# Expert stage of a vision tower: gathers issued one slot further ahead, row transposes behind the gate/up products, four output buffers, weights five slots ahead

### Which function is being tuned?

```python
scores = sqrt(softplus(flat @ router_w.T))
_, idx = top_k(scores + expert_bias, 4)          # 32 experts, 4 per token
topv = take_along_axis(scores, idx, 1); topv = topv / (topv.sum(1) + 1e-20)
probs = zeros((T, 32)).at[arange(T)[:, None], idx].set(topv)
for e in range(32):
    g = clip(flat @ wg[e].T, -7, 7)              # 512 -> 256
    u = clip(flat @ wu[e].T, -7, 7)
    out += probs[:, e:e+1] * ((silu(g) * u) @ wd[e].T)   # 256 -> 512
out = h + out + shared_expert(flat)
```

### What does the change do?

- GpSimd: the order in a slot's turn was scatter s, gather s+5, share and row index, wait for the landing of s. It is now scatter s, share and row index, gather s+6, wait for the landing of s. A gather goes into the buffer that slot s+2 leaves.
- TensorE: the row transposes of slot s+2 stood at the head of turn s; they now stand between the second half of gate/up of s+1 and the down product of s. The register load of the weight address is ahead of the waits.
- `ys` has four buffers and `sent` starts at 4.
- Weights: eight buffers, requested five slots ahead, with up to four in flight (was one slot ahead, four buffers).

```diff
-NS = SLOTS + 5
-WBUF = 4
+NS = SLOTS + 6
+WBUF = 8
+AHEAD = 5
...
-        ys = [sb(f"ys{n}", [128, DM]) for n in range(2)]
+        ys = [sb(f"ys{n}", [128, DM]) for n in range(UN)]
...
-        W_SEED, TX_SEED, GU_SEED, TA_SEED, Y_SEED, SENT_SEED = 4, 2, 1, 1, 2, 2
+        W_SEED, TX_SEED, GU_SEED, TA_SEED, Y_SEED, SENT_SEED = 4, 2, 1, 1, 2, UN
...
-                load(0, 0)
+                for slot in range(AHEAD):
+                    if slot >= UN:
+                        sp.wait_ge(w_ready[slot % UN], 16)
+                        sp.sem_inc(sp_turn, 1)
+                    load(slot, slot)
...
                             sp.wait_ge(y_full, it * UN + n - 2 + W_SEED)
                             sp.sem_inc(sp_turn, 1)
-                            load(it * UN + n + 1, n + 1)
-
-                            sp.wait_ge(w_ready[n % 2], (it * (UN // 2) + n // 2) * 16 + 16)
+                            sp.wait_ge(w_ready[(n + AHEAD) % UN], (it + (n + AHEAD) // UN - 1) * 16 + 16)
                             sp.sem_inc(sp_turn, 1)
+                            load(it * UN + n + AHEAD, n + AHEAD)
...
-                            pe.wait_ge(gathered[(n + 2) % 4], (it + (n + 2) // 4) * 16 + 16)
-                            transpose_rows(n + 2, s + 4)
-
-                            pe.wait_ge(w_ready[(n + 1) % 2], (it * (UN // 2) + (n + 1) // 2) * 16 + 16)
+                            nxt = weights(s + 1)
+                            pe.wait_ge(w_ready[(n + 1) % UN], (it + (n + 1) // UN) * 16 + 16)
                             pe.wait_ge(gu_taken, s + 1)
-                            nxt = weights(s + 1)
+                            pe.wait_ge(tx_taken, s + 4)
                             gate_up(n + 1, nxt, range(KC // 2))
...
                             gate_up(n + 1, nxt, range(KC // 2, KC))
+                            pe.wait_ge(gathered[(n + 2) % 4], (it + (n + 2) // 4) * 16 + 16)
+                            transpose_rows(n + 2, s + 4)
                             pe.wait_ge(ta_taken, s + 2)
...
-                            pool.wait_ge(tx_taken, s + 2 + TX_SEED)
-                            pool.wait_ge(share_ready, s + 2)
-                            pool.sem_inc(pool_turn, 1)
-                            gather(s + 5, n + 1, s + 5)
                             pool.wait_ge(gathered[(n + 2) % 4], (it + (n + 2) // 4) * 16 + 16)
                             pool.sem_inc(pool_turn, 1)
                             take_share(s + 2, n + 2)
                             take_rows_index(s + 1, n + 1)
+                            pool.wait_ge(tx_taken, s + 3 + TX_SEED)
+                            pool.wait_ge(share_ready, s + 3)
+                            pool.sem_inc(pool_turn, 1)
+                            gather(s + 6, n + 2, s + 6)
 
                             pool.wait_ge(scattered[n % 2], (it * (UN // 2) + n // 2) * 16 + 16)
```

More of the change, by code:

```diff
@@ L1353, in expert_stage @@
     WCOLS = KC * 2 * FF + FC * DM
-    assert UN == WBUF and SLOTS % UN == 0
+    assert SLOTS % UN == 0 and WBUF >= AHEAD + 3
     with ExitStack() as ctx:
@@ L1376, in expert_stage @@
         ident_ready = sem("ident_ready")
-        w_ready = [sem(f"w_ready{n}") for n in range(2)]
+        w_ready = [sem(f"w_ready{n}") for n in range(UN)]
         gathered = [sem(f"gathered{n}") for n in range(4)]
@@ L1411, in load @@
                                  T["wexp"][bass.ds(expert, 1), :, :].rearrange("o p n -> p (o n)"),
-                                 cond=first).then_inc(w_ready[n % 2], 16)
-                load(0, 0)
+                                 cond=first).then_inc(w_ready[n % UN], 16)
+                for slot in range(AHEAD):
[3 more added lines that the diff above has]
+                    load(slot, slot)
                 sp.sem_inc(y_full, W_SEED)
@@ L1421, in _ @@
                             sp.sem_inc(sp_turn, 1)
-                            load(it * UN + n + 1, n + 1)
-                            sp.wait_ge(w_ready[n % 2], (it * (UN // 2) + n // 2) * 16 + 16)
+                            sp.wait_ge(w_ready[(n + AHEAD) % UN], (it + (n + AHEAD) // UN - 1) * 16 + 16)
                             sp.sem_inc(sp_turn, 1)
-                sp.wait_ge(w_ready[0], turns(sp) * (16 * UN // 2) + 16)
-                sp.sem_inc(sp_turn, 1)
+                            load(it * UN + n + AHEAD, n + AHEAD)
+                for n in range(UN):
+                    sp.wait_ge(w_ready[n], turns(sp) * 16 + (32 if n < AHEAD - UN else 16))
+                    sp.sem_inc(sp_turn, 1)
             @block.tensor
@@ L1505, in _ @@
                             act.wait_ge(share_ready, s + 1)
-                            A.activation(ys[n % 2][:], yb[n % 2][:], ACT.Copy, scale=share[:, n:n + 1]).then_inc(y_ready, 1)
+                            A.activation(ys[n][:], yb[n % 2][:], ACT.Copy, scale=share[:, n:n + 1]).then_inc(y_ready, 1)
             @block.vector
@@ L1552, in _ @@
                     gather(n, n, n)
-                for n in range(2):
-                    pool.wait_ge(gathered[n], 16)
-                    take_share(n, n)
+                pool.wait_ge(gathered[0], 16)
+                take_share(0, 0)
                 pool.wait_ge(tx_taken, 1 + TX_SEED)
@@ L1558, in _ @@
                 gather(4, 0, 4)
+                pool.wait_ge(gathered[1], 16)
+                take_share(1, 1)
                 take_rows_index(0, 0)
+                pool.wait_ge(tx_taken, 2 + TX_SEED)
+                pool.wait_ge(share_ready, 2)
+                gather(5, 1, 5)
                 with pool.Fori(0, ITERS) as it:
@@ L1566, in _ @@
                             pool.sem_inc(pool_turn, 1)
-                            P.indirect_dma_start(T["acc"], bass.IndirectOffsetOnAxis(ap=sidx[n % 2][:], axis=0), ys[n % 2][:],
+                            P.indirect_dma_start(T["acc"], bass.IndirectOffsetOnAxis(ap=sidx[n % 2][:], axis=0), ys[n][:],
                                                  None, compute_op=ALU.add).then_inc(scattered[n % 2], 16)
-                            pool.wait_ge(tx_taken, s + 2 + TX_SEED)
-                            pool.wait_ge(share_ready, s + 2)
-                            pool.sem_inc(pool_turn, 1)
-                            gather(s + 5, n + 1, s + 5)
                             pool.wait_ge(gathered[(n + 2) % 4], (it + (n + 2) // 4) * 16 + 16)
@@ L1582, in _ @@
                 for n in range(4):
-                    pool.wait_ge(gathered[n], last * 16 + (32 if n == 0 else 16))
+                    pool.wait_ge(gathered[n], last * 16 + (32 if n < 2 else 16))
                     pool.sem_inc(pool_turn, 1)
```

### What did one profiled run look like?

How to read it: one execution, slowest core, us unless ns; L and a number is a source line. 1 busy time by engine, 2 the same in 40 slices (tenths; PEclk the granted TensorE clock), 3 DMA queues, 4 the chain that set the end, 5 groups by cost and what they waited for, 6 DMA issues and landing times. The chain is left out here.

```text
span 1401.0 us, 22789 instructions
## 1 busy us (share of the span) xinstructions
PE 1079.7 (77%) x5647; PEld 663.5 (47%) x5649; DVE 632.8 (45%) x1459; ACT 360.6 (26%) x1030; POOL 403.5 (29%) x583
## 2 busy tenths in 40 slices
PE   0443378888768888768997598989789889799965
PEld 0343367777657677633444243434334434344432
DVE  8999643554434544466877222222222222222221
ACT  2111044455335454422000022112111112121211
POOL 0000032022032122010048244444444444444533
PEclk9776689999989999979997799999999999899997
DMA  4144400000000000020041257656674776655583
GB/s 148 28 64 84 68 1 2 1 1 1 3 1 1 2 1 1 1 69 0 24 180 46 94 127 211 172 122 167 167 211 108 212 212 152 169 121 135 125 252 64
DMA packets 51114, 124.37 MB, mean 89 GB/s; under 512 B 21648, under 2 KB 22672, under 8 KB 46304
## 3 DMA queue, kind: packets, MB, share of 16 engines
q1 hardware_dynamic: 31824, 76.63, 17.2%
q0 software_dynamic: 19216, 46.82, 17.2%
HBM read 169.78 MB, written 35.44 MB: 146 GB/s over the span
## 5 line engine op out<-in xcount | busy, mean ns | idle before, releaser
L1447 PE MATMUL ex_gu<-ex_wt,ex_xT 128*128 x680 | 341.3, 626 | 23.0 <-issue 22.6
L1567 POOL DMA_INDIRECT out_dram<-ex_ys,ex_sidx x84 | 135.4, 1612 | 267.2 <-DMA out_dram<-ex_ys,ex_sidx 129.7
L1447 PEld LDWEIGHTS ex_gu<-ex_wt,ex_xT 128*128 128x128 f32 x680 | 121.9, 200 | 124.1 <-issue 124.1
L1484 PE MATMUL ex_y<-ex_wt,ex_actT 128*128 x336 | 157.9, 592 | 0.0
L1525 DVE TENSOR_SCALAR ex_gc<-ex_gu 128x256 f32<-128x256 f32 x84 | 35.6, 424 | 221.5 <-PE ex_gu L1447 220.9
L1506 ACT ACTIVATE ex_ys<-ex_y,ex_share 128x512 f32<-128x512 f32 x84 | 57.7, 687 | 259.8 <-PE ex_y L1484 249.7
L638 ACT ACTIVATE at_pg<-at_S,at_nmax 128x129 f32<-128x129 f32 (+1 forms) x256 | 104.9, 423 | 72.0 <-DVE at_nmax L750 65.3
L1529 DVE TENSOR_TENSOR ex_act<-ex_sil,ex_uc 128x256 f32<-128x256 f32 x84 | 35.8, 426 | 180.6 <-ACT ex_sil L1500 180.6
L750 DVE TENSOR_REDUCE at_nmax<-at_S 128x1 f32<-128x129 f32 (+1 forms) x256 | 81.9, 353 | 78.3 <-PE at_S L518 72.7
L1541 POOL DMA_INDIRECT ex_xg<-x_rows,ex_gidx x89 | 90.2, 1014 | 71.7 <-POOL ex_gidx L1538 71.7
L1438 PE MATMUL ex_tx<-ex_ident,ex_xg 128*128 128x128 f32 x344 | 56.3, 289 | 59.4 <-DMA ex_xg<-x_rows,ex_gidx 58.1
(11 more groups left out here) (303 smaller groups left out, 1949.6 us busy)
## 6 DMA issues: line engine op xcount, KB each, us to landing
ex_wt<-in_wexp_dram SPq DMA_DIRECT2D x85, 1536.0 KB
x_rows<-rt_xa SPq DMA_DIRECT2D x16, 272.0 KB
ssm_rows<-ssm_c SPq DMA_DIRECT2D x8, 512.0 KB, 3.8
H<-ssm_rows SPq DMA_DIRECT2D x16, 256.0 KB, 5.5
out_dram<-H SPq DMA_DIRECT2D x16, 256.0 KB
at_watt<-in_watt_dram SPq DMA_DIRECT2D x1, 1536.0 KB, 8.5
ex_xg<-x_rows,ex_gidx POOLq DMA_INDIRECT x89, 3.8
out_dram<-ex_ys,ex_sidx POOLq DMA_INDIRECT x84, 4.9
```

What stands on the lines that cost most here:

```text
L1447: last = M(gu[n % 2][:], xT[n % 2][:, kc, :], wt[:, bass.ds(base + kc * 2 * FF, 2 * FF)], start=(kc == 0), stop=(kc == KC - 1))
L1484: last = M(yb[n % 2][:], actT[:, c, :], wt[:, bass.ds(base + KC * 2 * FF + c * DM, DM)], start=(c == 0), stop=(c == FC - 1))
L1567: P.indirect_dma_start(T["acc"], bass.IndirectOffsetOnAxis(ap=sidx[n % 2][:], axis=0), ys[n % 2][:], None, compute_op=ALU.add).then_inc(sc ...
```

### How fast was the old version?

| | |
|---|---|
| median of 3 runs | 1400.87 us (1399.15 to 1401.68) |
| profiled execution | 1402.95 us, span 1401.0 us |
| granted TensorE clock, mean of the span | 0.918 of full speed |
| busy, of the span | PE 77%, DVE 45%, POOL 29%, ACT 26% |
| chain that ended last | scatter DMA (out_dram<-ex_ys) 24% of the span, gate/up products 5%, gather DMA 4% |
| scatters | 84, first issued at 801.4 us, last at 1387.7 us |
| weight loads issued | 85 instructions, of which those with a new expert move 1536 KB |

### Did it help?

New time over old: 0.9885, so faster.

The changed kernel takes 1385.68 us (median, 1381.55 to 1387.62) against 1400.01 us, ratio 0.9885 with a 95% interval of 0.9857 to 0.9913: 1.1% faster. That lies inside the stated range of 1346 to 1393 us, and the gain of 14 us is half of the 29 us that were forecast. The profiled execution has a span of 1385.5 us and a granted clock of 0.927. In the page after, the scatter is L1576, the gather L1546, the row transposes L1443, the scaling into `ys` L1511 and the share L1551.

What follows compares the result with a forecast made beforehand. TensorE (about 5.8 us a slot) and GpSimd's serial scatters (5.82 us) share the bound, with some 100 us over both floors. A 30 us gain on TensorE's side, less perhaps 2 us at the start, gave 1372 us, 8 in 10 between 1346 and 1393.

Steps and rivals of the forecast that it cites:

- What stays is the serial scatter: GpSimd's scatters still run one after another, an undisturbed one 5.82 us after the one before, 1.85 us of it idle.
- The gather waits should go: TensorE's waits for late gathers, 46.2 us in 17, should go, as each gather is asked for about two slots earlier.
- half of 51 us: 34 scatters wait 113.6 us for TensorE's side, 51 us after 1.85 each; half, times 84/72, is gained: 30 us.
- the slow scatters: Of 72 scatters 38 wait 109.3 us for the scatter before; beyond 1.85 us each, slow scatters cost 39 us.
- Four output buffers: Four output buffers let TensorE run on through a slow scatter; no separate size was given.
- TensorE's new cost: The activation is ready about 0.4 us later against its transposes, costing TensorE 0.1 to 0.3 us a slot.
- The start: Several loads beside the first gathers may cost 2 us.
- The other side: Loads four at a time lengthen each of 84 scatters by 0.4 us net, giving 1408 us; chance of slower 0.07.

### Why the time came out faster, by half of what was forecast

**The cause of the 1.1%.** It is the new order, and it gains only against the disturbance by the weight loads; neither of the other two parts gains anything by itself. With the new order alone (gathers one slot further ahead and behind the share, row transposes behind the second half of gate/up) the kernel took 1384.55 us, as much as the whole change (1385.68 us). With the weights five slots ahead alone it took 1401.79 us, with four output buffers alone 1401.68 us, against 1402.01 us before: nothing, with intervals of 0.3% to each side. With the weight loads cut to 64 of 3072 columns the kernel before took 1323.49 us and the changed one 1321.43 us (one run): without the loads there is next to nothing to gain. The two halves of the order, the earlier gather and the later transposes, were not run apart.

**"What stays is the serial scatter": right, and more so than forecast.** With two scatters in flight, into two tables, the changed kernel took 1321.73 us (one run, without the sum of the tables). In the changed kernel as it is, rows are ready 10.3 us (median) before their scatter is issued, and only 2 of 83 scatters (the first is left out) follow their rows within 1.3 us. The Trainium skill, page "DMA: Bandwidth & Descriptors", section "Rules for kernel authors", says why the wait may not simply be dropped: an accumulating DMA reads its destination and writes it later, and another write that lands between is lost. No run here shows that loss; the experiment with two in flight had two tables.

**"The gather waits should go": right.** TensorE's waits for gathers fell from 58.1 us in 20 to 8.4 us in one, the first of the stage. By itself this is no measure of the gain: most of these waits lay in time that the serial scatter needed anyway, and at most 5.9 us of them reached the scatters.

**The term that was mis-sized: half of 51 us, 30 us over the stage, for TensorE's side.** The prediction put every scatter whose wait was not named after the scatter before (34 of 72, 113.6 us) down to TensorE, took 1.85 us off each, and counted half of the rest, 30 us after scaling. Measured, the waits for TensorE's side that ended gave back 5.9 us at most. This is read from the time between the landing of one scatter and the issue of the next. It is 0.95 us when nothing else is waited for, and 2.07 us at every fourth slot, where the loop over four slots turns round; its sum over 83 intervals fell from 110.3 to 104.4 us. The prediction had taken the names of the waits at their word. Beside the landings and the end of each slot's scaling, they say something else:

- The 13 waits named "issue" (50.4 us) are all at every fourth slot, and each of these scatters came 2.07 or 2.08 us after the landing before. They waited for that landing and for the loop's turn, which costs some 20 x 1.1 = 22 us over the stage in every kernel with serial scatters and which no change of the order touches.
- Of the 17 waits named after the scaling, 6 had their rows ready 6 us before; they waited for the scatter before as well. The other 11 did follow their rows at once, yet together they came only 3.7 us later than the landings alone would have let them.
- Of the four named after the copy to `xT` (13.1 us), three came at the usual distance from the landing. The fourth is slot 37, 3.70 us after it. In the other traces with serial scatters this slot has 1.9 us, so 1.8 us are lost there.

Slot 68 of the kernel before is one of the six. Its scaling on ScalarE and its scatter on GpSimd, from the timelines of the two engines:

```profile
1276.92 0.69 ACT L1506 ACTIVATE ex_ys<-ex_y,ex_share 128x512 f32<-128x512 f32 x1 [3.06 <-PE ex_y L1484]
...
1283.84 1.60 POOL L1567 DMA_INDIRECT out_dram<-ex_ys,ex_sidx  x1 [4.62 <-ACT ex_ys L1506]
```

The rows were ready at 1277.61 us, 6.2 us before the scatter that is named after them. Slot 37 is the case that the prediction had in mind, a late gather on the chain, with slow products behind it; from the chain that ended last:

```profile
1049.98 1.09 PE ex_tx L1438 x4
...
1051.14 3.78 PE ex_gu L1447 x4
...
1059.42 0.70 ACT ex_ys L1506
...
1061.86 7.92 DMA out_dram<-ex_ys,ex_sidx
```

The scatter before, issued at 1053.35 us, had landed at 1058.16 us. So the mechanism exists, but of the 51 us it was some 5.5 us (3.7 + 1.8).

**The term that was taken as unchanged: the slow scatters.** The prediction put 39 us on them (over 72 scatters, 46 us over all) and let nothing of it go. They cost more, and some of it went. From the issue of a scatter to its landing, summed over 83 intervals, and from there to the next scatter:

| kernel | landings, us | from a landing to the next scatter, us |
|---|---|---|
| before | 476.0 | 110.3 |
| before, weights five slots ahead alone | 476.6 | 113.5 |
| before, four output buffers alone | 474.1 | 108.5 |
| before, new order alone | 462.5 | 104.4 |
| the whole change | 467.3 | 104.4 |
| before, light loads | 404.6 | 104.8 |
| the whole change, light loads | 403.2 | 104.6 |

The weight loads cost the kernel before 71 us in landings, and the changed one 64 us. With full loads the landings under the new order are 7 to 14 us shorter in sum than under the old one (one trace each; the two with the new order differ by 5 us), and the waits for late work are down to what they are without loads. A single landing of 4.9 us (median) grew to 11.2 us at most before and 9.0 us after; with light loads the longest was 6.6 us in the old order and 5.5 us in the new one. This agrees with the Trainium skill, page "DMA: Bandwidth & Descriptors", section "Issuing engines are not separate DMA queues", by which transfers of SyncE and of GpSimd run on the same 16 DMA engines and interleave. That the new order shortens the landings, and only while loads run, is shown; by which overlap it does so is left open. One candidate that no run tested: a gather is now issued 3.0 us (median) after the scatter ahead of it instead of 2.6 us.

The forecast was thus right in its direction and in the serial scatter that stays, but that its range held is in part luck. Of the 30 us from TensorE's side at most 6 came, and 9 us came from the landings, where it had counted on nothing.

**Four output buffers: the benefit claimed for them was not there.** The prediction let TensorE run on through a slow scatter because of them. ScalarE then waits for the share instead (136.6 us in 28 waits in the changed kernel): the share of slot s is taken on GpSimd after scatter s-2 has been issued, so rows can't be finished more than about two scatters ahead, whatever the buffers. The buffers did let rows be ready earlier (10.3 us before their scatter in the median, 6.0 us with the new order alone), and nothing came of it, since the scatter is what ends last.

**TensorE's new cost: right.** Its turn went from 5.81 to 5.98 us (0.17, forecast 0.1 to 0.3), and it stays below the pace of the scatters, 571.7 / 83 = 6.89 us (83 intervals in 571.7 us from the first to the last). **The start: no cost.** The first scatter was issued at 800.7 us (801.4 before), with the weights of the first five slots requested beside the first gathers. **The other side** (loads four at a time would lengthen more scatters, 1408 us) did not come: with that part alone the ratio is 0.9998.

### What carries over to other kernels?

A releaser in the profile names the last event, not the cause: to find what paces a serial chain, set each issue beside the moment its data were ready and beside the landing of the one before. Where the lag is several microseconds everywhere, the chain itself is the bound, and more buffers or earlier inputs in front of it can only return what it loses by starving. What is left here is in the chain: two scatters in flight, or loads too small to disturb it, took some 64 us off each, against the 14 us of the new order. Both figures are bounds, from kernels that leave work out.

### What did the runs show of the hardware?

- A weight load of 1.5 MB beside an accumulating scatter of 128 rows of 2 KB brings its landing from 4.9 us (median) to 9.0 us at most after the change (11.2 us before); with loads of 32 KB the longest was 5.5 us (6.6 us in the kernel before). Over 83 scatters in series the loads cost 64 us after the change and 71 us before.
- GpSimd issues the next scatter 0.95 us after the landing it waits for (median; 2.07 us at the turn of the loop).
- The turn of a loop over four slots adds about 1.1 us to GpSimd's serial interval (6.9 against 5.82 us) and, where TensorE sets the pace (two scatters in flight), 0.6 us to the interval of the scatters that follow it (median 6.57 against 5.96 us).
